# Value products of the second batch held with its query and key products in the last expert-attention stage

## The diff under test

The second batch's products hold q, k and v in 384 columns, as the first batch's do. The row of value units is gone, with its sums and its join. The steps of the loop fall from 32 to 24: 16 products of the second batch, and then the 8 output units of the first batch. The second batch's join stands behind product 15, and its attention stands between the first batch's output units. The first batch's attention stands closer together, behind products 12 to 15 on TensorE.

```diff
-ROWS = ((1, "values"), (0, "outputs"), (1, "outputs"))
-UBY_ACT = ((0, 2, 5), (0, 3, 6), (0, 2, 5))
+UBY_ACT = ((0, 3, 6), (0, 2, 5))
-STEPS = E1 + 2 * UNITS
-ATTEND_PE = ((12, 14, 15, 17), (21, 23, 26, 29))
-ATTEND_ACT = ((10, 12, 15, 17), (21, 23, 26, 28))
-ATTEND_DVE = ((9, 11, 14, 17), (21, 23, 26, 29))
-JOIN_AFTER = (6, 15, 24)
+STEPS = E1 + UNITS
+ATTEND_PE = ((12, 13, 14, 15), (17, 19, 21, 23))
+ATTEND_ACT = ((10, 12, 14, 15), (16, 18, 20, 23))
+ATTEND_DVE = ((9, 11, 13, 15), (16, 18, 20, 23))
+JOIN_AFTER = (6, 15)
...
-                three(pe, cols(RING[n % R], b), (tile(th, b), tile(tl, b)), (cols(pqh[:, e, :], b), cols(pql[:, e, :], b)), True, True).then_inc(mm_r, 1)
+                three(pe, RING[n % R][:, 0:W], (tile(th, b), tile(tl, b)), (pqh[:, e, :], pql[:, e, :]), True, True).then_inc(mm_r, 1)
...
                 if stage == 3:
                     pe.wait_ge(pT_r, b + 1)
-                    if b:
-                        pe.wait_ge(acc_r, B + 1)
                     pe.matmul(M[0][:, 0:S], acc[b][:, 2 * D:3 * D], pT[:, b, :], start=True, stop=True).then_inc(o_r, 1)
-            def unit(row, g):
-
-                b, kind = ROWS[row]
-                n, at = B * E1 + UNITS * row + g, slice(PAIR * g, PAIR * (g + 1))
-                if kind == "values":
-                    left, right = (tile(th, b), tile(tl, b)), (pqh[:, at, 2 * D:], pql[:, at, 2 * D:])
-                else:
-                    pe.wait_ge(ol_r, b + 1)
-                    pe.wait_ge(w_low, CHUNKS)
-                    left, right = (oh[:, b, :], ol[:, b, :]), (poh[:, at], pol[:, at])
+            def unit(b, g):
+
+                n, at = B * E1 + UNITS * b + g, slice(PAIR * g, PAIR * (g + 1))
+                pe.wait_ge(ol_r, b + 1)
+                pe.wait_ge(w_low, CHUNKS)
                 freed(n - R)
-                three(pe, RING[n % R][:, 0:PAIR * D], left, right, True, True).then_inc(unit_r, 1)
+                three(pe, RING[n % R][:, 0:PAIR * D], (oh[:, b, :], ol[:, b, :]), (poh[:, at], pol[:, at]), True, True).then_inc(unit_r, 1)
...
                 for b in range(B):
                     if step == JOIN_AFTER[b]:
                         join(b)
-                if step == JOIN_AFTER[B]:
-                    join_units(0)
                 for b in range(B):
                     if step in ATTEND_DVE[b]:
                         attend(b, ATTEND_DVE[b].index(step))
+            join_units(0)
+            for g in UBY_DVE[1]:
+                add_unit(1, g)
             join_units(1)
-            for g in UBY_DVE[2]:
-                add_unit(2, g)
-            join_units(2)
...
-            for g in UBY_ACT[2]:
-                scale_unit(2, g)
+            for g in UBY_ACT[1]:
+                scale_unit(1, g)
...
             for g in range(UNITS):
-                unit(2, g)
+                unit(1, g)
```

More of the change, by code:

```diff
@@ L262, in y_of @@
         return home[:, b * D:(b + 1) * D]
-    def cols(ap, b):
-        return ap[:, 0:W if b < B - 1 else 2 * D]
-    def unit_sums(row):
-        b, kind = ROWS[row]
-        if kind == "values":
[L272 to L277, removed]
     def quad_cols(ap, q):
@@ L428, in _ @@
                     if m == 1:
-                        pool.tensor_tensor(cols(side[b], b), cols(scaled[(n - 2) % SCALED], b), cols(scaled[(n - 1) % SCALED], b), ALU.add).then_inc(sadd_r, 2)
+                        pool.tensor_tensor(side[b], scaled[(n - 2) % SCALED][:], scaled[(n - 1) % SCALED][:], ALU.add).then_inc(sadd_r, 2)
                     if m > 1:
                         pool.wait_ge(sadd_r, n - 1)
[L432 to L436, removed]
+                        pool.tensor_tensor(side[b], side[b], scaled[(n - 1) % SCALED][:], ALU.add).then_inc(sadd_r, 1)
+            for b in range(B):
+                into = xside[:, b, :]
+                for m, g in enumerate(UBY_ACT[b]):
+                    n = count_to(UBY_ACT, b, g)
                     pool.wait_ge(usc_r, n)
@@ L697, in add @@
                     dve.wait_ge(mm_r, E1 * b + e + 1)
-                    y = cols(RING[(E1 * b + e) % R], b)
-                into = cols((acc, odd)[k % 2][b], b)
+                    y = RING[(E1 * b + e) % R][:, 0:W]
+                into = (acc[b][:], odd[b])[k % 2]
                 if k < 2:
@@ L709, in join, with add_unit @@
                 dve.wait_ge(add_r, count_to(BY_DVE, b, BY_DVE[b][-2]))
-                into = (acc, odd)[len(BY_DVE[b]) % 2][b]
-                link.on(dve.tensor_tensor(cols(into, b), cols(into, b), cols(side[b], b), ALU.add))
+                into = (acc[b][:], odd[b])[len(BY_DVE[b]) % 2]
+                link.on(dve.tensor_tensor(into, into, side[b], ALU.add))
                 dve.wait_ge(add_r, count_to(BY_DVE, b, BY_DVE[b][-1]))
                 link.wait()
[L714 to L721, removed]
+                dve.tensor_tensor(acc[b][:], acc[b][:], odd[b], ALU.add).then_inc(acc_r, 1)
+            def add_unit(b, g):
+                dve.wait_ge(unit_r, UNITS * b + g + 1)
+                dve.wait_ge(w16_r, b + 1)
                 for c in range(PAIR):
-                    n, k = PAIR * (count_to(UBY_DVE, row, g) - 1) + c + 1, PAIR * UBY_DVE[row].index(g) + c
-                    y, w = RING[(B * E1 + UNITS * row + g) % R][:, c * D:(c + 1) * D], unit_weight(row, PAIR * g + c)
-                    into = unit_sums(row)[k % 2]
+                    n, k = PAIR * (count_to(UBY_DVE, b, g) - 1) + c + 1, PAIR * UBY_DVE[b].index(g) + c
+                    y, w = RING[(B * E1 + UNITS * b + g) % R][:, c * D:(c + 1) * D], w16[:, b, PAIR * g + c:PAIR * g + c + 1]
+                    into = (x, xodd)[k % 2][:, b, :]
                     if k > 1:
                         dve.wait_ge(uadd_r, n - 2)
-                    if k == 1 or k == 0 and kind == "values":
+                    if k == 1:
                         dve.tensor_scalar(into, y, w, None, ALU.mult).then_inc(uadd_r, 1)
@@ L732, in add_unit, with join_units @@
                         dve.scalar_tensor_tensor(into, y, w, into, ALU.mult, ALU.add).then_inc(uadd_r, 1)
[L734 to L740, removed]
+            def join_units(b):
+                dve.wait_ge(uadd_r, PAIR * count_to(UBY_DVE, b, UBY_DVE[b][-1]))
+                link(dve.tensor_tensor(x[:, b, :], x[:, b, :], xodd[:, b, :], ALU.add))
+                dve.wait_ge(uside_r, count_to(UBY_ACT, b, UBY_ACT[b][-1]))
+                dve.tensor_tensor(x[:, b, :], x[:, b, :], xside[:, b, :], ALU.add).then_inc(put_r, 1)
             rest(3, 0)
@@ L913, in scale @@
                     act.wait_ge(mm_r, n + 1)
-                    y = cols(RING[n % R], b)
-                act.activation(cols(scaled[k % SCALED], b), y, ACT.Identity, scale=ex[:, b, e:e + 1]).then_inc(scaled_r, 1)
+                    y = RING[n % R][:, 0:W]
+                act.activation(scaled[k % SCALED][:], y, ACT.Identity, scale=ex[:, b, e:e + 1]).then_inc(scaled_r, 1)
             def attend(b, stage):
@@ L930, in attend, with scale_unit @@
                     act.activation(oh[:, b, :], M[0][:, 0:S], ACT.Copy).then_inc(oh_r, 1)
-            def scale_unit(row, g):
-                b, kind = ROWS[row]
-                n, k = UNITS * row + g, count_to(UBY_ACT, row, g) - 1
+            def scale_unit(b, g):
+                n, k = UNITS * b + g, count_to(UBY_ACT, b, g) - 1
                 act.wait_ge(unit_r, n + 1)
-                if kind == "outputs":
-                    act.wait_ge(w16_r, b + 1)
+                act.wait_ge(w16_r, b + 1)
                 if k >= 2:
@@ L941, in scale_unit @@
                     mm = act.activation(uscaled[k % 2][:, c, :], RING[(B * E1 + n) % R][:, c * D:(c + 1) * D], ACT.Identity,
-                                        scale=unit_weight(row, PAIR * g + c))
+                                        scale=w16[:, b, PAIR * g + c:PAIR * g + c + 1])
                 mm.then_inc(usc_r, 1)
```

## What the kernel has to compute

```python
def moe_proj(p):
    y = jnp.einsum('nc,ech->neh', x, p)
    return jnp.einsum('ne,neh->nh', w, y)
q = moe_proj(q_proj).reshape(b, t, -1)
k = moe_proj(k_proj).reshape(b, t, -1)
v = moe_proj(v_proj).reshape(b, t, -1)
scores = jnp.einsum('bth,bsh->bts', q, k) / jnp.sqrt(jnp.asarray(h, q.dtype))
attn = jax.nn.softmax(scores, axis=-1)
o = jnp.einsum('bts,bsh->bth', attn, v).reshape(n, h)
z = jnp.einsum('ne,nh->enh', w, o)
out = jnp.einsum('enh,ehc->nc', z, o_proj)
```

## The kernel as it stood

| | |
|---|---|
| Time, median of 3 runs | 107.21 us (107.13 to 107.25) |
| Time of the profiled execution | 107.04 us |
| Its span, slowest core | 105.2 us (cores 103.5 to 105.2) |
| TensorE busy | 89.5 us (85%) |
| VectorE busy | 71.2 us (68%) |
| ScalarE busy | 53.8 us (51%) |
| GpSimd busy | 60.4 us (57%) |
| Chain that ended last | PE 49%, DVE 32%, issue 8%, ACT 7%, POOL 2% |

### Its profile

How to read it: one execution, slowest core, us unless ns; L and a number is a source line. 1 busy time by engine, 2 the same in 40 slices (tenths; PEclk the granted TensorE clock), 3 DMA queues, 4 the chain that set the end, 5 groups by cost and what they waited for, 6 DMA issues and landing times.

```text
span 105.2 us, 2441 instructions; the slowest of 8 cores (103.5 to 105.2 us)
## 1 busy us (share of the span) xinstructions
PE 89.5 (85%) x862; PEld 70.7 (67%) x862; DVE 71.2 (68%) x208; ACT 53.8 (51%) x136; POOL 60.4 (57%) x106
## 2 busy tenths in 40 slices
PE   5999996998969699999886699789992899899860
PEld 1599653762658699996864266279982798788850
DVE  4752886327616826787588732678999869999892
ACT  4124627664497776592740756136642134656640
POOL 7981497002589998449999600483288036272780
PEclk9999999999999999999999999999999579999999
DMA  2989999997100000000000000000000000000000
GB/s 95 147 213 382 412 241 280 333 386 296 83 16 0 0 0 6 0 0 0 6 0 0 0 6 0 0 0 0 0 6 3 0 0 0 0 0 6 0 25 25
DMA packets 2765, 7.80 MB, mean 74 GB/s; under 512 B 313, under 2 KB 1473, under 8 KB 2626
## 3 DMA queue, kind: packets, MB, share of 16 engines
q1 hardware_dynamic: 2610, 7.52, 23.2%
q10 hardware_dynamic: 144, 0.13, 0.4%
HBM read 7.52 MB, written 0.13 MB: 73 GB/s over the span
## 4 chain that ended last, share of the span: by engine, by line
PE 49%; DVE 32%; issue 8%; ACT 7%; POOL 2%; DVEq 0%; POOLq 0%; ACTq 0%
DVE neg_max L487 6%; PE banks L1202 6%; PE banks L1055 5%; PE banks L81 4%; PE banks L83 3%; PE banks L82 3%; PE banks L1039 3%; PE banks L1084 3%; PE banks L1046 3%; PE banks L981 3%; PE banks L998 2%; DVE qkv L704 2%; DVE q L494 2%; PE banks L1020 2%; DVE pv L704 2%
## 5 line engine op out<-in xcount | busy, mean ns | idle before, releaser
L346 POOL TENSOR_TENSOR proj_qkv_low<-proj_qkv,proj_qkv_high 128x384 fp32r<-128x384 f32 x16 | 15.6, 1005 | 4.8 <-ACT proj_qkv_high L785 4.8
L81 PE MATMUL banks<-proj_qkv_high,tT_high 128*128 128x256 f32 (+1 forms) x40 | 13.7, 342 | 2.6 <-DVE qkv L704 2.5
L824 ACT ACTIVATE probs<-banks 128x512 f32<-128x512 f32 x16 | 8.3, 602 | 9.2 <-PE banks L1055 9.2
L82 PE MATMUL banks<-proj_qkv_low,tT_high 128*128 128x256 f32 (+1 forms) x40 | 12.6, 316 | 0.0
L83 PE MATMUL banks<-proj_qkv_high,tT_low 128*128 128x256 f32 (+1 forms) x40 | 12.6, 316 | 0.0
L487 DVE TENSOR_REDUCE neg_max<-banks 128x16 f32<-128x2048 f32 x4 | 9.2, 2288 | 2.7 <-PE banks L1055 2.7
L81 PEld LDWEIGHTS banks<-proj_qkv_high,tT_high 128*128 128x128 f32 x40 | 8.3, 206 | 3.5 <-DVE qkv L704 3.0
L915 ACT ACTIVATE scaled<-banks,ex 128x384 f32<-128x384 f32 (+1 forms) x11 | 5.9, 532 | 8.2 <-PE banks L83 8.2
L981 PE MATMUL banks<-warm 128*128 128x512 bf16 x24 | 8.3, 421 | 1.1 <-POOL warm L357 1.1
L1202 PE MATMUL banks<-ew,hidden 128*128 128x128 f32 x64 | 8.3, 277 | 0.9 <-ACT vaug L800 0.9
L1202 PEld LDWEIGHTS banks<-ew,hidden 128*128 128x128 f32 x64 | 7.7, 191 | 1.1 <-issue 1.0
(11 more groups left out here) (209 smaller groups left out, 250.3 us busy)
## 6 DMA issues: line engine op xcount, KB each, us to landing
proj_qkv<-in_proj_qkv SPq DMA_DIRECT2D x4, 768.0 KB, 14.4
ew<-in_ew SPq DMA_DIRECT2D x4, 512.0 KB, 7.3
proj_o<-in_proj_o SPq DMA_DIRECT2D x1, 1024.0 KB, 19.9
attn<-in_attn SPq DMA_DIRECT2D x1, 384.0 KB, 8.2
attn<-in_attn SPq DMA_DIRECT2D x2, 128.0 KB, 3.3
rows<-in_rows SPq DMA_DIRECT2D x1, 140.0 KB, 6.8
x_res<-in_x ACTq DMA_DIRECT2D x1, 128.0 KB, 2.4
ctx<-in_ctxT SPq DMA_DIRECT2D x1, 128.0 KB, 2.2
```

The source lines that it names most:

```text
L81: pe.matmul(out, ah, bh, start=first, stop=False)
L82: pe.matmul(out, ah, bl, start=False, stop=False)
L346: pool.tensor_tensor(l, whole, f32(h), ALU.subtract).then_inc(w_low, 1)
L824: act.activation(probs[b][:, j], G[b][:, j, :].rearrange("p (q s) -> p q s", s=S), ACT.Exp, scale=SCALE).then_inc(exp_r, 1)
```

## A guess before measuring

The prediction took TensorE and VectorE to share the bound. The second batch's later attention, less a shorter tail, moved the last addition from 103.2 to 104.5, 1.3 us later, 108.5; it forecast 108.4 us, between 107.0 and 109.4.

## On the chip

Run time went up by 2.5%.

The changed kernel takes 109.75 us (109.52 to 110.52, 4 runs) against 107.23 us before (107.13 to 107.26). It is slower by 2.5 us, with a ratio of 1.025 and a 95% interval of 1.0185 to 1.0314. The forecast was 1.2 us; the direction held, the time lies above the range.

A forecast was written before the change was run, and what follows sets the result against it.

The forecast's parts named there:

- TensorE's columns stay equal: Last stage, TensorE: 16 products of 256 and 8 value units of 256 become 16 products of 384, 0.17 us per matmul.
- VectorE saves 1.1 us: Last stage, VectorE: eleven additions of 0.39 and ten of 0.26 become eleven of 0.53; the values' join goes too.
- The join comes 2.5 us later: Second batch's join on VectorE: q and k joined at 92.1 before; now all 384 columns joined at 94.6.
- Output units wait behind the join, and two of them stand ahead of the transposes: First batch's low part follows the join (94.9); second batch's low part comes 5.8 us after the join instead of 6.3, at 100.4.
- the half clock of 82 to 85 us: Second batch's products: TensorE busy throughout, at first at half clock, 3.40 of 3.40 us at a granted 0.51.
- The tail shrinks from 4.85 to 4.15 us: From the second batch's low part to the last addition: shorter because the first batch's last unit is done earlier.
- The sum: End of the last addition: 104.5 against 103.2, so 1.3 us later, giving 108.5 us.
- The other side: VectorE's work is the true bound, attention's waits are filled, its saving shows at the end: 106.1 us; faster given 0.18.

## Looking back

### Why the prediction was right in direction and too small

**The main cause.** The change takes 2.5 us more (109.75 against 107.23 us), and two things make it up.

- The second batch's attention starts only when all 384 columns are joined; before, it started from q and k while the values were still being made. With the value units kept and only that attention put behind the values, the kernel took 108.15 against 107.03 us: 1.1 us.
- The rest comes of one place in VectorE's order: the first batch's low part of o, which every output unit of that batch needs, stands behind the second batch's join. With the low part made ahead of the join the changed kernel took 108.42 us, 1.4 us behind instead of 2.5, so this is 1.1 us. It has two parts. TensorE stands for 1.72 us, and then two output units run ahead of the transposes of the second batch's q and k. And at the end of the pause its granted clock falls, to 0.51 for 3.40 us. With the pause filled by products of zeros and the order left as changed, the clock stayed at 1.00 on every core, and the kernel was 1.5% behind instead of 2.5%. So by the times nearly all of this part is the clock. What the order costs beside it the times don't resolve (1.5% with zeros against 1.4% with the low part ahead, within their intervals).

The two times of 1.1 us are 0.3 short of the 2.5, which is within the intervals. The length of the last stage on single cores, compared at the same number of half-clock stretches (3.4 us each at a granted clock of about 0.5), gives 0.9 to 1.0 us for the late start, 0.7 for the order and 1.1 for the second stretch, on the cores that have two. Together that is 2.7 to 2.8 us, and the stage grew by 2.7 us, from 33.9 us with one stretch before to 36.6 us with two.

**TensorE's columns stay equal: right. VectorE saves 1.1 us: hardly seen.** The wide matmuls take 0.17 us each, and the additions of 384 columns follow each other at 0.54 us (93.63 to 94.17), as forecast. But VectorE's busy time in the last stage fell by only 0.1 us, from 30.65 to 30.54 us in the median of the cores. The forecast counted the second batch's operations alone, and others grew: the second operation of the first batch's join took 1.36 to 1.42 us on seven cores (0.56 on the eighth), against 0.56 to 1.08 before, and the operation that adds a batch's two sums of output units 0.45 to 0.51 us against 0.29. Why they grew no run here shows. What was saved was of no use either: VectorE's idle time in that stage grew from 2.2 to 3.5 us on the cores before to 4.8 to 6.1 us. On core 0 2.17 us of it is the wait for the second batch's transposes.

**The join comes 2.5 us later: right.** From the stage's start to the join's end it is 25.33 us on core 3, which had one half-clock stretch and kept full clock behind the join, against 22.67 on the same core before: 2.7 us.

**Output units wait behind the join, and two of them stand ahead of the transposes: right, and half of it missed.** The prediction saw the order and put 5.8 us from the join's end to the second batch's low part. On core 3 it was 5.45 us, shorter than forecast. On core 0, where the clock fell, it was 6.64 us (95.38 to 102.02). The step that failed is that no term stood for the clock: the prediction names the half clock of 82 to 85 us, where TensorE is busy throughout, but gives the new pause of TensorE no effect on the clock behind it. The trace before shows such a pair. TensorE idles 2.04 us up to 80.79 on core 0, and by 82.2 the clock is halved:

```profile
80.79 0.39 PE L81 MATMUL banks<-proj_qkv_high,tT_high 128*128 128x256 f32 x1 [2.04 <-DVE qkv L704]
```

The Trainium skill's page "TensorE: Matmul & The Clock Gate", in "Part 1: The HAM clock gate", says that the half rate is the default state and that activity releases it; the changed kernel's run with the pause and the run with zeros in it agree, at 0.69 and 1.00 (core 1, 94.4 to 97.8 us).

**The tail shrinks from 4.85 to 4.15 us: wrong, and this is the term that was mis-sized.** It measured 4.75 us, on core 0 and on core 3 alike. The first batch's last additions were out of the way, as forecast, but two things held the end where it was. VectorE stood for 0.54 us until GpSimd's sum of the first batch was there (102.99). And TensorE makes the second batch's eight output units only behind its low part: they end 3.12 us behind it, as they did before (98.37 to 101.49, now 102.02 to 105.14). The seventh ends at 104.81, just as VectorE is free to take it (104.83). Which of the two would have held the tail alone, no run here shows.

**The sum.** The terms gave 1.3 us for the stage. On core 3 it is 1.74 us: 0.2 more at the join, 0.35 less to the low part, 0.6 more in the tail, so that one error hides part of another. The second half-clock stretch puts 1.1 us on top on the cores that have two.

**The other side, work saved on VectorE showing at the end: it did not.** It would have needed the attention's waits to be filled; the two units that could fill the join's time were locked behind it. The Trainium skill's page "Perfetto Trace Analysis", in "Tensor Engine Instruction (MATMUL, LD_WEIGHTS)", calls the queues of ScalarE, VectorE and GpSimd strictly first in, first out. The trace agrees: the low part's input was ready at 94.23, and it began at 95.30, when the join ahead of it was coming to its end (95.38).

What stays open is why the lower clock follows a pause on some cores and not on others. The pause of 1.72 us was followed by it on seven of eight. The earlier pause of 2.0 us, which all eight cores have in both kernels, was followed by it on seven before and on four as changed.

### What to carry to other kernels

Splitting a product so that the part that starts the next dependent chain is finished first can be worth more than the extra additions it costs. Here the late start of the chain cost 1.1 us, and giving up the split took only 0.1 us off VectorE's busy time. When pieces move together, look on each in-order engine for a short operation that others wait for and that now stands behind a long one. And count a new pause of TensorE twice, as the wait itself and as the lower clock that may follow it. To tell the two apart, fill the pause with products that nothing uses.

### What the runs showed of the hardware

A pause of TensorE of 1.72 us came with a half-clock stretch of about 3.4 us at its end or shortly behind on seven of eight cores. Pauses of 0.69 and 0.71 us in the same part of the stage, in the two runs that had those, were followed by none on any of 16 cores. Products of zeros in bf16, 1.67 us of them, kept the clock at 1.00 on all eight cores, as useful products do. A half-clock stretch cost the last stage 1.1 to 1.2 us each time: 33.9 against 32.75 us before, 36.6 against 35.5 changed, 34.9 against 33.7 with the low part ahead, 35.5 against 34.35 with the zeros.
